# Two propagation products with LayerNorm: the extra row tiles on all eight array tiles, the main part in two halves

## The chip, the cores and the metric

The kernel runs on one core of one Trainium2 chip. The metric is the device time in microseconds (us) of one execution, as a median over runs. All data are fp32.

## The reference, cut to what matters

`x` is 5120 x 64, `adj` is a dense 5120 x 5120 matrix (104.9 MB in fp32). With `h = relu(layernorm(x))` the layer computes

```python
u = par_u[0] * par_u[1] * (diag_u[:, None] * h[:nu] @ W_u) + h[:nu]
i = par_i[0] * par_i[1] * (diag_i[:, None] * h[nu:] @ W_i) + h[nu:]
e = concatenate([u, i])
g = adj.T @ e            # 5120 x 64
y = adj @ g              # 5120 x 64
out = x + layernorm(y) * gamma + beta + h
```

Nearly all of the work is in the two products with `adj`: it is read once from memory and used twice on the chip.

## The kernel before, in words

`adj` is cut into 10 column blocks, called panels (k = 0 to 9), of 512 columns each. A panel has 40 row tiles of 128 rows; four row tiles make a group, so a panel is loaded in 10 DMAs of 1 MB (`load(k, g)`, g = 0 to 9). The tile `nat` holds two panels, so panel k+2 goes where panel k lay.

For a panel three things happen.

- **gather(k, g)** on TensorE (L426 to L435, the matmul at L432): `adj.T @ e` for this panel. Each of the 40 row tiles gives two matmuls of K = 128, N = 256, for the two halves of the 512 columns, into the accumulator `acc1[k % 2]` (half of PSUM bank 6 or 7).
- **The turn.** VectorE transposes every group of `nat` in place, in blocks of 32 x 32 (`turn`, L333), and the accumulator into `g_turn` (`turn_g`, L339). `turn_g(k)` stands after the first seven `turn(k, g)` and waits for the whole gather of the panel. ScalarE then copies `g_turn` in 16 small copies into `g_rep` (`spread_g`, L256). Each copy raises `g_ok`.
- **scatter(k, r)** on TensorE (L451 to L480): the panel's part of `adj @ g`. These matmuls have K = 32 and M = 64, so the array works as eight array tiles: four row quadrants q, two column halves c. A main block (L439) covers 16 row tiles in one matmul of N = 512, into bank q. The 8 first row tiles ("lo", the extra ones; 40 = 8 + 2 x 16) are covered by lo blocks (L446) of N = 256, where two quadrants share a bank (4 or 5). There are 128 main blocks and 64 lo blocks a panel. An fp32 matmul appears in the trace as two records, each with its own weight load.

The 20 rounds of a scatter: rounds 0 to 3 and 12 to 19 have one main block for each of the eight array tiles. Rounds 4 to 11 are mixed: four array tiles (two quadrants, both column halves) take a main block of N = 512, and the other four take two lo blocks of N = 256 each. As two quadrants share a bank for lo, rounds 8 to 11 wait by `lo_half` for the end of round 7. Round 11 raises `lo_done`, round 19 raises `p2_done`.

The order on TensorE from panel 1 on is written out: rounds 0 to 9 of panel k, gather(k+1, 0..9), rounds 10 to 19 of panel k. In the last panel eight small matmuls (L519) finish the lo rows between rounds 15 and 16.

The SyncE queue issues all loads in order. For panel k (k from 2 on), groups 0 and 1 wait for `lo_done` of panel k-2, and the groups 2 to 9 wait for its `p2_done`:

```python
for k in range(2, panels):
    sp.wait_ge(lo_done, k - 1)
    for g in range(groups):
        if GROUP * g == LO:
            sp.wait_ge(p2_done, k - 1)
        load(k, g)
```

After the last panel the sums are copied from PSUM (L265, L281, L398), centred and turned back by small matmuls (L511, L519), normalised on ScalarE and VectorE (`finish`) and stored.

Of the kernel before, what the change touches and what calls it, by code (L numbers as in the profile page):

```python
# [11 lines left out]
HALF = 64  # L12
Q = 32
QUADS = P // Q
SUB = 4
W = 512
BLOCKS = W // Q
OCT = BLOCKS // 2
WH = W // 2
GROUP = SUB  # L20
LO = 8
MAIN = 16
ROUNDS = 20
SPLIT = 10
PRE_GROUPS = [4, 4, 4, 4, 8, 8, 8]
PRE_MAX = max(PRE_GROUPS)
EPS = 1e-5
# [2 lines left out]
def gnn_kernel(nc, x, adj, w_u, diag_u, par_u, w_i, diag_i, par_i, gamma, beta, out):  # L30
    n, d = x.shape
    users = diag_u.shape[0]
    tiles = n // P
    user_tiles = users // P
    panels = n // W
    groups = tiles // GROUP
# [4 lines left out]
    last = panels - 1  # L41
# [5 lines left out]
    with ctx:  # L47
# [3 lines left out]
        def sem(name):  # L51
            return ctx.enter_context(nc.semaphore(name))
# [3 lines left out]
        nat = sb("nat", [P, 2, tiles, W])  # L56
# [3 lines left out]
        g_rep = sb("g_rep", [P, 2, BLOCKS, d])  # L60
# [32 lines left out]
        hT_lo = end_sb(LO * P).rearrange("p (t q a) -> p t q a", q=QUADS, a=Q)  # L93
# [2 lines left out]

        bank = [ctx.enter_context(nc.psum_tensor(f"bank{b}", [P, 512], F32)) for b in range(8)]
        h_main = bank[0:4]
        h_lo = bank[4:6]
        acc1 = [bank[6][:, 0:WH], bank[7][:, 0:WH]]  # L100
        e_ps = bank[7][:, :].rearrange("p (t c) -> p t c", c=d)

        OUT_TILES = [0, LO, LO + MAIN, LO + LO, LO + MAIN + LO]
# [27 lines left out]
        p1_done = sem("p1_done")  # L131
        g_turned = sem("g_turned")
        g_ok = sem("g_ok")
        turned = sem("turned")
        lo_half = sem("lo_half")
        lo_done = sem("lo_done")
        p2_done = sem("p2_done")
        hlo_ok = sem("hlo_ok")
        hA_ok = sem("hA_ok")
# [13 lines left out]
        def quad(q):  # L153
            return slice(Q * q, Q * (q + 1))

        def half(c):
            return slice(HALF * c, HALF * (c + 1))

        @block.sync
        def _(sp):  # L160
            def x_load(g):
                a, b = pre_at[g], pre_at[g + 1]
                sp.dma_start(x_sb[:, a:b, :].rearrange("p (s u) c -> p s u c", u=SUB),
                             x_v[:, a // SUB:b // SUB]).then_inc(x_in[g], 16)

            def load(k, g):
                src = adj[GROUP * P * g:GROUP * P * (g + 1), W * k:W * (k + 1)]
                dst = nat[:, k % 2, GROUP * g:GROUP * (g + 1), :]
                sp.dma_start(dst, src.rearrange("(p u) j -> p u j", u=SUB)).then_inc(loaded[k % 2][g], 16)  # L169

            x_load(0)
            for g in range(groups):
                load(0, g)
                if g + 1 < n_pre:
                    x_load(g + 1)
            for g in range(groups):
                load(1, g)
            for k in range(2, panels):
                sp.wait_ge(lo_done, k - 1)
                for g in range(groups):  # L180
                    if GROUP * g == LO:
                        sp.wait_ge(p2_done, k - 1)
                    load(k, g)
            for i, t in enumerate(OUT_TILES):
                sp.wait_ge(o_ok, i + 1)
                sp.dma_start(out_v[:, t // SUB:(t + LO) // SUB],
                             o_sb[:, i].rearrange("p (s u) c -> p s u c", u=SUB)).then_inc(stored, 16)
            sp.wait_ge(stored, 16 * len(OUT_TILES))
# [29 lines left out]
        def _(act):  # L218
# [42 lines left out]
                spread_g(k)  # L261

            act.wait_ge(lo_done, panels)
            for b in range(2):
                nc.scalar.copy(hT_lo[:, :, 2 * b:2 * b + 2, :].rearrange("p t q a -> p q t a"),  # L265
                               h_lo[b][:, :].rearrange("p (q t a) -> p q t a", q=2, a=Q)).then_inc(hlo_ok, 1)

            def square(i):
                act.wait_ge(d_done, i + 1)
# [19 lines left out]
        def _(dve):  # L289
# [38 lines left out]
                nc.vector.tensor_tensor(e, e, h_sb[:, g % 2, 0:size, :], ALU.add).then_inc(e_ok, 1)  # L328

            def turn(k, g):  # L330
                dve.wait_ge(p1_done, groups * k + g + 1)
                a = nat[:, k % 2, GROUP * g:GROUP * (g + 1), :].rearrange("p t j -> p (t j)")
                nc.vector.transpose(a, a).then_inc(turned, 1)  # L333

            def turn_g(k):
                dve.wait_ge(p1_done, groups * (k + 1))
                if k:
                    dve.wait_ge(g_ok, G_COPIES * k)
                nc.vector.transpose(g_turn[:], acc1[k % 2]).then_inc(g_turned, 1)  # L339

            def turn_pre(g):
                for a in range(pre_at[g] // GROUP, pre_at[g + 1] // GROUP):
# [23 lines left out]
            turn_g(0)  # L366
            turn_pre(n_pre - 1)
            for k in range(1, panels):
                for g in range(7):
                    turn(k, g)  # L370
                turn_g(k)
                for g in range(7, groups):
                    turn(k, g)

            def finish(i):
# [28 lines left out]
        def _(pe):  # L404
# [20 lines left out]

            def gather(k, g):  # L426
                pe.wait_ge(loaded[k % 2][g], 16 * (k // 2 + 1))
                if k >= 2 and g == 0:
                    pe.wait_ge(g_turned, k - 1)
                for t in range(GROUP * g, GROUP * (g + 1)):  # L430
                    for c in range(2):
                        i = nc.tensor.matmul(acc1[k % 2][half(c), :], e_sb[:, t, :],  # L432
                                             nat[:, k % 2, t, WH * c:WH * (c + 1)],
                                             start=(t == 0), stop=(t == tiles - 1))
                i.then_inc(p1_done, 1)  # L435

            def main_block(k, q, c, i):
                a = nat[quad(q), k % 2, LO + MAIN * c:LO + MAIN * (c + 1), quad(i)]
                return nc.tensor.matmul(h_main[q][half(c), :], g_rep[quad(q), k % 2, i, :], a,  # L439
                                        start=(k == 0 and i == 0), stop=(k == last and i == BLOCKS - 1),  # L440
                                        tile_position=(Q * q, HALF * c))

            def lo_block(k, q, c, i):
                a = nat[quad(q), k % 2, 0:LO, quad(i)]
                at = q % 2 * LO * Q
                return nc.tensor.matmul(h_lo[q // 2][half(c), at:at + LO * Q], g_rep[quad(q), k % 2, i, :], a,  # L446
                                        start=(k == 0 and i < 2 and q % 2 == 0),
                                        stop=(k == last and i >= BLOCKS - 2 and q % 2 == 1),
                                        tile_position=(Q * q, HALF * c), skip_group_check=True)

            def scatter(k, r):  # L451
                if r == 0:
                    pe.wait_ge(turned, groups * (k + 1))
                    pe.wait_ge(g_ok, G_COPIES * k + G_COPIES // 2)
                if r == 4:
                    if k:
                        pe.wait_ge(lo_done, k)
                    pe.wait_ge(g_ok, G_COPIES * (k + 1))
                if r == 8:
                    pe.wait_ge(lo_half, k + 1)  # L460
                if 4 <= r < 12:

                    odd = r // 8
                    for c in range(2):
                        for q in (1 - odd, 3 - odd):
                            main_block(k, q, c, 4 + r % 4)
                    for half_round in range(2):
                        for c in range(2):
                            for q in (odd, 2 + odd):
                                i = lo_block(k, q, c, 4 * (r % 4) + 2 * half_round + c)  # L470
                    if r == 7:
                        i.then_inc(lo_half, 1)
                    if r == 11:
                        i.then_inc(lo_done, 1)
                else:
                    for c in range(2):
                        for q in range(QUADS):
                            i = main_block(k, q, c, r if r < 4 else r - 4)
                    if r == ROUNDS - 1:
                        i.then_inc(p2_done, 1)  # L480

            pe.wait_ge(ident_ok, 1)
            pre_transpose(0)
# [1 line left out]
            for g in range(n_pre):  # L485
# [8 lines left out]
                    gather(0, a)  # L494
                if g + 2 < n_pre:
                    pre_transpose(g + 2)
            for g in range(groups):
                gather(1, g)
            for r in range(ROUNDS):
                scatter(0, r)  # L500
            for k in range(1, last):
                for r in range(SPLIT):
                    scatter(k, r)
                for g in range(groups):
                    gather(k + 1, g)
                for r in range(SPLIT, ROUNDS):
                    scatter(k, r)

            def rows_of(i, t):
                c = (OUT_TILES[i] - LO) // MAIN  # L510
                return nc.tensor.matmul(d_ps[i][:, t, :], hT[half(c), (OUT_TILES[i] - LO) % MAIN + t, :, :],  # L511
                                        cen2[half(c), :], start=True, stop=True)

            for r in range(16):
                scatter(last, r)
            pe.wait_ge(cen2_ok, 1)
            pe.wait_ge(hlo_ok, 2)
            for t in range(LO):
                i = nc.tensor.matmul(d_ps[0][:, t, :], hT_lo[:, t, :, :], cen2[:], start=True, stop=True)  # L519
            i.then_inc(d_done, 1)  # L520
            for r in range(16, ROUNDS):
                scatter(last, r)
            pe.wait_ge(hA_ok, 2)
            pe.wait_ge(hV_ok, 2)
            pe.wait_ge(g_ok, G_COPIES * panels)
# [28 lines left out]
```

## Time and profile before

| | |
|---|---|
| median of 3 runs | 432.18 us (431.0 to 432.58) |
| the profiled execution | 432.4 us, of it a span of 430.5 us from the first to the last instruction |
| PE (TensorE matmul) busy | 390.1 us, 91% |
| PE weight loads busy | 273.6 us, 64% |
| DVE (VectorE) busy | 268.3 us, 62% |
| ACT (ScalarE) busy | 79.6 us, 18% |
| mean granted TensorE clock | 0.974 |
| queue of the loads | 107.49 MB, 69.3% of 16 engines' time |

A busy share is an average over stages with different limits. Matmuls are pipelined, so a busy PE is not a PE at its peak; and a transfer that is busy 69% of the time can still be what every panel waits for. The chain of work that ended last, followed back from the end, tells which wait sets each stage.

### The profile page before, as it was taken

How to read it: one execution, taken by the hardware profiler on the slowest of the kernel's cores; microseconds unless marked ns; L12 is line 12 of the kernel's file. 1: busy time of each engine (PE TensorE's matmuls, PEld its weight loads, DVE VectorE, ACT ScalarE, POOL GpSimd, SP SyncE). 2: the span in 40 equal slices, each digit the busy share in tenths (PEclk: the TensorE clock that was granted, in tenths of full speed). 3: DMA queues.
4: the chain of work that ended last, by engine and by line, in shares of the span. 5: the costliest groups of instructions: out<-in, count | busy, mean ns of one | idle time of the engine just before them, and what ended most of it. 6: DMA issues, size and time to landing. Idle time of an engine off the chain costs nothing.

```text
span 430.5 us, 11988 instructions
## 1 busy us (share of the span) xinstructions
PE 390.1 (91%) x5640; PEld 273.6 (64%) x5640; DVE 268.3 (62%) x255; ACT 79.6 (18%) x192; POOL 18.5 (4%) x27
## 2 busy tenths in 40 slices
PE   2768999999999989999999999999899999999940
PEld 2445766687567647766766766776586577667730
DVE  2889999902970775199079349609825961990166
ACT  2112141500050005005002300500320050050130
POOL 4324200000000000000000000000000000000000
PEclk9896999999999999999999999999999999999995
DMA  7999990079929956993993897599299659900012
GB/s 211 365 381 387 387 356 0 3 240 376 360 89 313 390 195 215 392 367 119 336 387 146 296 390 293 197 322 390 88 340 386 239 200 379 386 18 3 2 50 73
DMA packets 57201, 108.37 MB, mean 252 GB/s; under 512 B 3360, under 2 KB 5920, under 8 KB 57152
## 3 DMA queue, kind: packets, MB, share of 16 engines
q1 hardware_dynamic: 55552, 107.49, 69.3%
q8 instruction: 44, 0.72, 0.7%
q10 hardware_dynamic: 1472, 0.05, 0.2%
q0 software_dynamic: 128, 0.07, 0.2%
q14 instruction: 5, 0.04, 0.0%
HBM read 106.29 MB, written 1.31 MB: 250 GB/s over the span
## 4 chain that ended last, share of the span: by engine, by line
PE 38%; DMA 27%; SPq 21%; DVE 10%; issue 2%; ACT 2%; DVEq 0%; ACTq 0%
DMA nat<-in_adj 27%; PE bank L439 22%; SPq L169 21%; PE bank L432 10%; PE bank L446 3%; DVE nat L333 2%; DVE e_sb L328 1%; PE bank L423 1%; DVE st L302 1%; DVE e_sb L326 1%; DVE h_sb L309 1%; DVE nat L388 1%; DVE nat L383 1%; DVE nat L393 1%; DVE mv L305 1%
## 5 line engine op out<-in xcount | busy, mean ns | idle before, releaser
L333 DVE STREAM_TRANSPOSE nat<-nat 128x2048 f32<-128x2048 f32 x100 | 221.7, 2276 | 111.6 <-PE bank L432 111.6
L432 PE MATMUL bank<-nat,e_sb 128*64 128x256 f32 x1600 | 185.2, 390 | 10.8 <-DMA nat<-in_adj 6.7
L439 PE MATMUL bank<-nat,g_rep 32*64 32x512 f32 x2560 | 178.9, 589 | 0.6
L432 PEld LDWEIGHTS bank<-nat,e_sb 128*64 128x64 f32 x1600 | 114.4, 140 | 78.6 <-DMA nat<-in_adj 13.7
L439 PEld LDWEIGHTS bank<-nat,g_rep 32*64 32x64 f32 x2560 | 111.2, 132 | 34.3 <-issue 6.5
L256 ACT COPY g_rep<-g_turn 32x256 f32<-32x256 f32 x160 | 64.4, 402 | 274.2 <-DVE g_turn L339 270.5
L446 PE MATMUL bank<-nat,g_rep 32*64 32x256 f32 x1280 | 83.6, 380 | 0.0
L446 PEld LDWEIGHTS bank<-nat,g_rep 32*64 32x64 f32 x1280 | 59.2, 131 | 8.7 <-issue 0.5
L379 DVE TENSOR_REDUCE ssq<-nat 128x8 f32<-128x512 f32 x5 | 3.4, 682 | 21.8 <-ACT nat L270 21.8
L410 PE MATMUL bank<-ident,h_sb 128*64 128x128 f32 x40 | 6.5, 304 | 10.8 <-DVE h_sb L316 10.8
L423 PEld LDWEIGHTS bank<-wts,hT 64*128 64x128 f32 x80 | 10.2, 201 | 4.5 <-issue 4.5
L423 PE MATMUL bank<-wts,hT 64*128 64x64 f32 x80 | 11.2, 290 | 1.5 <-ACT hT L233 1.5
L410 PEld LDWEIGHTS bank<-ident,h_sb 128*64 128x64 f32 x40 | 4.1, 119 | 12.5 <-issue 7.9
L339 DVE STREAM_TRANSPOSE g_turn<-bank 128x256 f32<-128x256 f32 x10 | 4.4, 441 | 10.5 <-PE bank L432 10.5
L233 ACT COPY hT<-bank 64x512 f32<-64x512 f32 x10 | 5.5, 579 | 15.1 <-PE bank L410 15.1
L214 POOL TENSOR_TENSOR x_sb<-x_sb,bet 128x256 f32<-128x256 f32 (+1 forms) x7 | 8.0, 1139 | 4.0 <-DMA bet<-in_L_gnn_ln_beta 3.6
L210 POOL TENSOR_TENSOR x_sb<-x_sb,h_sb 128x256 f32<-128x256 f32 (+1 forms) x7 | 6.7, 958 | 25.9 <-DVE h_sb L316 25.9
L302 DVE BATCH_NORM_STATS2 st<-x_sb 128x6 f32<-128x64 f32 x40 | 5.5, 204 | 2.9 <-DMA x_sb<-in_x 2.9
L328 DVE TENSOR_TENSOR e_sb<-e_sb,h_sb 128x256 f32<-128x256 f32 (+1 forms) x7 | 6.0, 853 | 0.2
L227 ACT ACTIVATE sd<-mv,eps 128x4 f32<-128x4 f32 (+1 forms) x7 | 2.1, 299 | 21.4 <-DVE h_sb L309 21.3
L511 PE MATMUL bank<-cen,nat 64*128 64x64 f32 x64 | 3.8, 273 | 1.8 <-ACT nat L281 1.8
L511 PEld LDWEIGHTS bank<-cen,nat 64*128 64x128 f32 x64 | 3.7, 188 | 2.6 <-ACT nat L281 2.6
(33 smaller groups left out, 45.5 us busy)
## 6 DMA issues: line engine op xcount, KB each, us to landing
nat<-in_adj SPq DMA_DIRECT2D x100, 1024.0 KB, 13.0
result<-nat SPq DMA_DIRECT2D x5, 256.0 KB, 2.1
x_sb<-in_x SPq DMA_DIRECT2D x3, 256.0 KB, 11.7
x_sb<-in_x SPq DMA_DIRECT2D x4, 128.0 KB, 9.0
gam<-in_L_gnn_ln_gamma POOLq DMA_DIRECT2D x1, 32.0 KB, 6.1
bet<-in_L_gnn_ln_beta POOLq DMA_DIRECT2D x1, 32.0 KB, 7.1
coef<-in_L_gnn_diag_u ACTq DMA_DIRECT2D x1, 8.0 KB, 2.3
wts<-in_L_gnn_W_u ACTq DMA_DIRECT2D x1, 16.0 KB, 4.6
```

What stands on the lines that cost most here:

```text
L169: sp.dma_start(dst, src.rearrange("(p u) j -> p u j", u=SUB)).then_inc(loaded[k % 2][g], 16)
L214: nc.gpsimd.tensor_tensor(rows, rows, bet[:].unsqueeze(1).broadcast_to([P, size, d]), ALU.add).then_inc(y_step, 1)
L256: nc.scalar.copy(g_rep[quad(q), k % 2, OCT * c:OCT * (c + 1), Q * a:Q * (a + 1)], g_turn[quad(2 * c + a), :].rearrange("p (s i) -> p s i", ...
L302: step(nc.vector.bn_stats(st1[:, t, :], rows[:, t, :]))
L328: nc.vector.tensor_tensor(e, e, h_sb[:, g % 2, 0:size, :], ALU.add).then_inc(e_ok, 1)
L333: nc.vector.transpose(a, a).then_inc(turned, 1)
L410: i = nc.tensor.transpose(hT1_bank(t), h_sb[:, g % 2, t, :], ident[:])
L423: i = nc.tensor.matmul(e_ps[:, t, :], hT1[:, t, :], w, start=True, stop=True)
L432: i = nc.tensor.matmul(acc1[k % 2][half(c), :], e_sb[:, t, :], nat[:, k % 2, t, WH * c:WH * (c + 1)], start=(t == 0), stop=(t == tiles - 1))
L439: return nc.tensor.matmul(h_main[q][half(c), :], g_rep[quad(q), k % 2, i, :], a, start=(k == 0 and i == 0), stop=(k == last and i == BLOCK ...
L446: return nc.tensor.matmul(h_lo[q // 2][half(c), at:at + LO * Q], g_rep[quad(q), k % 2, i, :], a, start=(k == 0 and i < 2 and q % 2 == 0), ...
L511: return nc.tensor.matmul(d_ps[i][:, t, :], hT[half(c), (OUT_TILES[i] - LO) % MAIN + t, :, :], cen2[half(c), :], start=True, stop=True)
```

## The change

The lo blocks no longer run beside main blocks. `scatter_lo(k)` runs all 64 of them in 8 steps, one for each of the eight array tiles, with a PSUM bank for each quadrant (banks 4 to 7, first half); it raises `lo_done`. The accumulators of the gather move to the second halves of banks 6 and 7. As a first matmul with `start=True` would clear flags for its whole bank, the gather from panel 2 on adds onto zeros that a new VectorE memset writes after `turn_g` (`acc_zero`).

The main part has matmuls of N = 256 instead of 512: `scatter(k, 0)` takes the first 8 of the 16 row tiles of each column half over all 16 blocks, `scatter(k, 1)` the other 8. The first raises `first_done`, the second `p2_done`. There are thus 256 main blocks a panel in place of 128.

The order on TensorE is now lo(k), scatter(k, 0), gather(k+1), scatter(k, 1). Groups are gathered, turned and loaded in the order 0, 1, 2, 3, 6, 7, 4, 5, 8, 9. Loads of panel k+2 are freed in three parts: two groups by `lo_done(k)`, four by `first_done(k)`, four by `p2_done(k)`.

```diff
+PART = MAIN // 2
+ORDER = (0, 1, 2, 3, 6, 7, 4, 5, 8, 9)
+FIRST = 6
+LO_STEPS = BLOCKS // 2
-        h_lo = bank[4:6]
-        acc1 = [bank[6][:, 0:WH], bank[7][:, 0:WH]]
+        h_lo = [b[:, 0:LO * Q] for b in bank[4:8]]
+        acc1 = [bank[6][:, WH:W], bank[7][:, WH:W]]
...
             for k in range(2, panels):
                 sp.wait_ge(lo_done, k - 1)
-                for g in range(groups):
-                    if GROUP * g == LO:
+                for i, g in enumerate(ORDER):
+                    if i == LO // GROUP:
+                        sp.wait_ge(first_done, k - 1)
+                    if i == FIRST:
                         sp.wait_ge(p2_done, k - 1)
                     load(k, g)
...
                 nc.vector.transpose(g_turn[:], acc1[k % 2]).then_inc(g_turned, 1)
+                dve.wait_ge(g_turned, k + 1)
+                nc.vector.memset(acc1[k % 2], 0.0).then_inc(acc_zero, 1)
...
-                for g in range(7):
+                for g in ORDER[0:7]:
                     turn(k, g)
                 turn_g(k)
-                for g in range(7, groups):
+                for g in ORDER[7:]:
                     turn(k, g)
...
+            def main_block(k, q, c, part, i):
+                at = LO + MAIN * c + PART * part
+                a = nat[quad(q), k % 2, at:at + PART, quad(i)]
+                return nc.tensor.matmul(h_main[q][half(c), PART * Q * part:PART * Q * (part + 1)],
+                                        g_rep[quad(q), k % 2, i, :], a, ...
...
+            def scatter_lo(k):
+                pe.wait_ge(turned, groups * k + LO // GROUP)
+                pe.wait_ge(g_ok, G_COPIES * (k + 1))
+
+                pe.wait_ge(acc_zero, max(k + 1, 2))
+                for r in range(LO_STEPS):
                     for c in range(2):
                         for q in range(QUADS):
+                            i = lo_block(k, q, c, 2 * r + c)
+                i.then_inc(lo_done, 1)
+
+            def scatter(k, part):
+                pe.wait_ge(turned, groups * k + (groups if part or k == 0 else FIRST))
+                for s in range(BLOCKS):
+                    if s == 0 and part == 0:
+                        pe.wait_ge(g_ok, G_COPIES * k + G_COPIES // 2)
+                    if s == OCT and part == 0:
+                        pe.wait_ge(g_ok, G_COPIES * (k + 1))
+                    for c in range(2):
+                        for q in range(QUADS):
+                            i = main_block(k, q, c, part, s)
+                i.then_inc(p2_done if part else first_done, 1)
...
-            for r in range(ROUNDS):
-                scatter(0, r)
+            scatter(0, 0)
+            scatter(0, 1)
+            scatter_lo(0)
             for k in range(1, last):
-                for r in range(SPLIT):
-                    scatter(k, r)
-                for g in range(groups):
+                scatter_lo(k)
+                scatter(k, 0)
+                for g in ORDER:
                     gather(k + 1, g)
-                for r in range(SPLIT, ROUNDS):
-                    scatter(k, r)
+                scatter(k, 1)
...
-            for r in range(16):
-                scatter(last, r)
+            scatter_lo(last)
+            scatter(last, 0)
             pe.wait_ge(cen2_ok, 1)
-            pe.wait_ge(hlo_ok, 2)
+            pe.wait_ge(hlo_ok, QUADS)
...
-            for r in range(16, ROUNDS):
-                scatter(last, r)
+            scatter(last, 1)
```

ScalarE copies the lo sums at the end in four pieces, one for each bank, instead of two.

## Rows read from the trace of the kernel before

**Rows 1.** Chain that ended last, panels 3 and 4: start us, duration us, what.
```profile
217.72 13.96 DMA nat<-in_adj
...
231.73 1.95 PE bank L432 x16
...
242.75 0.54 SPq L169
...
253.88 14.24 DMA nat<-in_adj
...
268.16 1.95 PE bank L432 x16
270.11 0.38 PE bank L439
```
**Rows 2.** Busy time by stretch, gathers (odd lines) and scatters of panels 4 and 5.
```profile
core 0: us, PE busy (x) PEld busy (x) DVE busy (x) ACT busy (x) POOL busy (x), PEclk, DMA share, GB/s
215.56:233.61 18.05, 17.64 (x163) 11.31 (x161) 15.47 (x7) 0.00 (x0) 0.00 (x0) 1.00 0.84 310
233.61:251.99 18.38, 18.32 (x387) 14.15 (x385) 7.03 (x4) 6.44 (x16) 0.00 (x0) 1.00 0.77 271
```
**Rows 3.** The same view, the slowest gather (panel 2) and the last (panel 9).
```profile
102.95:122.67 19.72, 18.08 (x163) 11.13 (x161) 15.47 (x7) 0.00 (x0) 0.00 (x0) 1.00 0.79 293
...
362.50:380.89 18.39, 17.79 (x164) 11.23 (x161) 15.47 (x7) 0.00 (x0) 0.00 (x0) 1.00 0.83 307
```
**Rows 4.** Timeline: start us, us, engine, line, operation, count, idle before: one gather and what follows.
```profile
215.56 15.76 PE L432 MATMUL bank<-nat,e_sb 128*64 128x256 f32 x144
217.56 15.47 DVE L333 STREAM_TRANSPOSE nat<-nat 128x2048 f32<-128x2048 f32 x7 [13.23 <-PE bank L432]
...
233.73 0.45 DVE L339 STREAM_TRANSPOSE g_turn<-bank 128x256 f32<-128x256 f32 x1 [0.70 <-PE bank L432]
...
234.21 6.80 ACT L256 COPY g_rep<-g_turn 32x256 f32<-32x256 f32 x16 [29.62 <-DVE g_turn L339]
```
**Rows 5.** Timeline of PE in the mixed rounds 4 to 7 of panel 4.
```profile
247.46 0.41 PE L446 MATMUL bank<-nat,g_rep 32*64 32x256 f32 x4
...
247.89 0.41 PE L446 MATMUL bank<-nat,g_rep 32*64 32x256 f32 x4
...
248.11 0.41 PE L446 MATMUL bank<-nat,g_rep 32*64 32x256 f32 x4
...
248.32 0.41 PE L446 MATMUL bank<-nat,g_rep 32*64 32x256 f32 x4
```
**Rows 6.** Timeline, rounds 8 and 9 of panel 4, weight loads too.
```profile
249.85 0.15 PEld L439 LDWEIGHTS bank<-nat,g_rep 32*64 32x64 f32 x4 [0.51 <-PE bank L446]
249.85 0.66 PE L439 MATMUL bank<-nat,g_rep 32*64 32x512 f32 x4
...
250.33 0.61 PE L439 MATMUL bank<-nat,g_rep 32*64 32x512 f32 x4
...
250.76 0.61 PE L439 MATMUL bank<-nat,g_rep 32*64 32x512 f32 x4
```
**Rows 7.** Chain that ended last, from the first gathers to panel 2.
```profile
75.48 3.62 PE bank L439 x64
...
86.78 6.91 PE bank L439 x119
...
93.71 0.54 SPq L169
...
106.75 14.00 DMA nat<-in_adj
120.75 0.04 issue
120.79 1.95 PE bank L432 x16
```
**Rows 8.** Page, part 2: load rate in 40 slices of 10.8 us.
```profile
GB/s 211 365 381 387 387 356 0 3 240 376 360 89 313 390 195 215 392 367 119 336 387 146 296 390 293 197 322 390 88 340 386 239 200 379 386 18 3 2 50 73
```
**Rows 9.** Chain that ended last, the end of the kernel.
```profile
404.50 1.93 PE bank L519 x16
406.42 3.70 PE bank L439 x64
410.15 1.08 ACT nat L281 x2
411.23 0.59 issue
411.82 2.02 PE bank L511 x32
```
**Rows 10.** Timeline of VectorE at the end.
```profile
410.44 1.28 DVE L398 COPY nat<-bank 128x512 f32<-128x512 f32 x2
```
**Rows 11.** Page, part 5: costliest groups, with the mean ns of one.
```profile
L439 PEld LDWEIGHTS bank<-nat,g_rep 32*64 32x64 f32 x2560 | 111.2, 132 | 34.3 <-issue 6.5
```

More of the change, by code:

```diff
@@ L22 @@
 MAIN = 16
-ROUNDS = 20
-SPLIT = 10
+PART = MAIN // 2
+ORDER = (0, 1, 2, 3, 6, 7, 4, 5, 8, 9)
+FIRST = 6
+LO_STEPS = BLOCKS // 2
 PRE_GROUPS = [4, 4, 4, 4, 8, 8, 8]
@@ L134, in gnn_kernel @@
         turned = sem("turned")
-        lo_half = sem("lo_half")
+        acc_zero = sem("acc_zero")
         lo_done = sem("lo_done")
+        first_done = sem("first_done")
         p2_done = sem("p2_done")
@@ L263, in _ @@
             act.wait_ge(lo_done, panels)
-            for b in range(2):
-                nc.scalar.copy(hT_lo[:, :, 2 * b:2 * b + 2, :].rearrange("p t q a -> p q t a"),
-                               h_lo[b][:, :].rearrange("p (q t a) -> p q t a", q=2, a=Q)).then_inc(hlo_ok, 1)
+            for q in range(QUADS):
+                nc.scalar.copy(hT_lo[:, :, q, :], h_lo[q].rearrange("p (t a) -> p t a", a=Q)).then_inc(hlo_ok, 1)
             def square(i):
@@ L330, in turn @@
             def turn(k, g):
-                dve.wait_ge(p1_done, groups * k + g + 1)
+                at = g if k == 0 else ORDER.index(g)
+                dve.wait_ge(p1_done, groups * k + at + 1)
                 a = nat[:, k % 2, GROUP * g:GROUP * (g + 1), :].rearrange("p t j -> p (t j)")
@@ L427, in gather @@
                 pe.wait_ge(loaded[k % 2][g], 16 * (k // 2 + 1))
-                if k >= 2 and g == 0:
-                    pe.wait_ge(g_turned, k - 1)
+                if k >= 2 and g == ORDER[0]:
+                    pe.wait_ge(acc_zero, k - 1)
                 for t in range(GROUP * g, GROUP * (g + 1)):
@@ L433, in gather @@
                                              nat[:, k % 2, t, WH * c:WH * (c + 1)],
-                                             start=(t == 0), stop=(t == tiles - 1))
+                                             start=(k < 2 and t == 0), stop=(g == ORDER[-1] and t % GROUP == GROUP - 1),
+                                             skip_group_check=True)
                 i.then_inc(p1_done, 1)
[L437 to L441, printed above, removed]
+            def main_block(k, q, c, part, i):
+                at = LO + MAIN * c + PART * part
+                a = nat[quad(q), k % 2, at:at + PART, quad(i)]
+                return nc.tensor.matmul(h_main[q][half(c), PART * Q * part:PART * Q * (part + 1)],
+                                        g_rep[quad(q), k % 2, i, :], a,
+                                        start=(k == 0 and i == 0 and part == 0),
+                                        stop=(k == last and i == BLOCKS - 1 and part == 1),
+                                        tile_position=(Q * q, HALF * c), skip_group_check=True)
@@ L443, in lo_block @@
             def lo_block(k, q, c, i):
                 a = nat[quad(q), k % 2, 0:LO, quad(i)]
[L445 to L448, printed above, removed]
+                return nc.tensor.matmul(h_lo[q][half(c), :], g_rep[quad(q), k % 2, i, :], a,
+                                        start=(k == 0 and i < 2), stop=(k == last and i >= BLOCKS - 2),
@@ L449, in lo_block @@
                                         tile_position=(Q * q, HALF * c), skip_group_check=True)
[L451 to L475, printed above, removed]
+            def scatter_lo(k):
[3 more added lines that the diff above has]
+                for r in range(LO_STEPS):
@@ L476, in scatter @@
                     for c in range(2):
                         for q in range(QUADS):
-                            i = main_block(k, q, c, r if r < 4 else r - 4)
-                    if r == ROUNDS - 1:
-                        i.then_inc(p2_done, 1)
+                            i = lo_block(k, q, c, 2 * r + c)
[8 more added lines that the diff above has]
+                    for c in range(2):
+                        for q in range(QUADS):
+                            i = main_block(k, q, c, part, s)
+                i.then_inc(p2_done if part else first_done, 1)
@@ L496, in _ @@
                     pre_transpose(g + 2)
-            for g in range(groups):
+            for g in ORDER:
                 gather(1, g)
-            for r in range(ROUNDS):
-                scatter(0, r)
+            scatter(0, 0)
+            scatter(0, 1)
+            scatter_lo(0)
             for k in range(1, last):
-                for r in range(SPLIT):
-                    scatter(k, r)
-                for g in range(groups):
+                scatter_lo(k)
+                scatter(k, 0)
+                for g in ORDER:
                     gather(k + 1, g)
-                for r in range(SPLIT, ROUNDS):
-                    scatter(k, r)
+                scatter(k, 1)
             def rows_of(i, t):
```

## The prediction, made before the change was run

> **What bounds the kernel now.** I read the chain that ended last first, because the page has PE busy for 91% of the span and the load queue for 69%, and neither says who waits for whom. In a steady panel the chain is a ring [rows 1]: the last scatter round of a panel ends, SyncE issues at 242.75 the eight loads that waited for it, the last of them lands at 268.12, its group is gathered in 1.95 us, and the ten scatter rounds behind it lead to the next release. The ring from one last group to the next (231.73 to 268.16) is 36.43 us. So the loads set the end of every gather, though PE has hardly any idle time. Next I cut PE's time at the starts of gather and scatter [rows 2, 3]. A scatter between two gathers takes 18.38 us. A gather takes 18.05 us in panels 4 and 5, 19.72 us in panel 2 and 18.39 us in panel 9. In eight such windows (panels 2 to 9) the gathers sum to 149.3 us. The granted clock is 1.00 in all of them, the 2.4 GHz level.
>
> How long is a gather that waits for nothing? In panel 4, 144 matmul records run without a stall in 15.76 us [rows 4]; less one duration of 0.38 us, that is 107.6 ns from start to start. For 160 records it is 17.2 us, and with the turnover to the scatter (the last sixteen start at 231.73 and the scatter at 233.61, 0.16 us more than 16 x 107.6 ns) 17.4 us. So 149.3 - 8 x 17.4, some 10 us, is waiting for loads.
>
> **What the scatter must cost.** On an array tile, N = 256 matmuls follow each other every 0.215 to 0.216 us (from 247.46 to 247.89 in two steps, then 248.11 and 248.32) [rows 5], and N = 512 matmuls every 0.43 us (250.33, 250.76) [rows 6]. In units of 0.2156 us a scatter is 80 units before (20 rounds of 4) and 80 after (lo 16, two halves of 32), or 17.25 us. What stands above it in the 18.38 us goes away, but for the turnovers: the wait for `lo_half`, with PE idle for 0.51 us in front of round 8 [rows 6], and the skew where rounds change between mixed and plain. I keep 0.15 us for the turnovers, so 17.4 us after and a saving of 1.0 us a panel.
>
> **Can eight array tiles take N = 256?** This is the price that no row shows outright. After, 640 records have to start in 17.25 us, one pair of weight load and matmul every 27 ns. Before, a mixed round has 12 pairs in 0.43 us, 36 ns each, the most that was sustained, while at the release of a wait four weight loads start within 0.02 us (0.15 us less one duration of 0.13), about 7 ns each [rows 6, 11]. So the spacing lies between 7 and 36 ns as far as issue goes. I take 27 ns, set by the array tiles: in the mixed rounds both column halves of two quadrants already run N = 256 back to back at 0.216 us, with their weight loads hidden [rows 5], and 36 ns is what the long matmuls beside them allow, no limit of issue that shows. Two records of N = 256 take 0.431 us and one of N = 512 takes 0.43 us, so the second weight load of a halved main block costs nothing that shows.
>
> The Trainium skill ("TensorE: Matmul & The Clock Gate", What overlaps and what doesn't) says that a weight load overlaps running matmuls only if the row group differs. Both column halves share a row group, so by that rule part of each load would lie bare. The trace speaks against it [rows 5]: if a load of 0.13 us lay bare, two matmuls of N = 256 could not take the time of one of N = 512.
>
> **The new wait.** `scatter_lo(k)` needs all 16 copies of `g_ok`; before, rounds 10 to 19 gave them cover. The gather of a panel ends, `turn_g` takes 0.45 us from 233.73, and the copies end at 241.01, which is 7.40 us after the scatter began at 233.61 [rows 2, 4]. In that time PE now has `scatter(k-1, 1)` alone, 32 units and 0.05 us, 6.95 us. PE idles for 0.45 us, and with the semaphore and the refilling of the array I take 0.55 us a panel. Bounds: 0 if the copies start earlier, 0.9 us if `turn_g` slips. It does not slip through the turns: the seventh ends at 217.56 + 15.47 = 233.03, and an unstalled gather of the same start ends at 233.05. Behind the waiting instruction stands the whole of lo, scatter(k, 0) and the next gather, so it counts in full.
>
> The memset is a VectorE pass over 128 x 256 in PSUM, between the nearest rows of 0.1 us (nothing but its start) and 0.45 us (the transpose of the same tile) [rows 4]. It lies behind `turn_g` and delays only the last three turns, which end some 8 us after the gather, while their reader (`scatter(k, 1)`) comes 35 us after it and the gather that wants the zeros 18 us after. I cost it at nothing; without that cover it would be 0.45 us a panel.
>
> **The loads.** Count from the end of panel k's last half. The four loads that it frees land in 2.4 us to the first bytes, four times 2.7 us (1.05 MB at 387 GB/s [rows 8]) and a straggler of up to 1.7 us: 15 us. They are wanted seventh to tenth: 0.6 + 3.5 + 6.9 + 0.2 us until gather(k+2) begins, and 10.3 us for its first six groups, 21.5 us for the first and 26.6 for the last. The other six are freed a gather earlier. So at least 11 us of slack, and PE alone sets the period: 17.4 + 17.4 + 0.55 = 35.4 us. SyncE's queue stays in the order in which PE frees things, with one exception.
>
> **The start.** All loads of panel 2 stand behind `lo_done` of panel 0, and lo(0) now comes last. Before, the eight loads of groups 2 to 9 are issued at 93.71 and the last lands at 120.75, 27.0 us; groups 0 and 1 went ahead, at the end of round 11, at 86.78 [rows 7]. After, lo(0) ends at 75.48 + 80 x 0.2156 + 0.2 = 92.9, all ten are issued then, and two more groups are 5.4 us: 92.9 + 27.0 + 5.4 = 125.3. In other panels eight loads take 25.4 us (242.75 to 268.12), so 123.7 to 125.3; I take 124.7. The gather then ends at 124.7 + 1.9 = 126.6 against 122.67, a loss of 3.9 us. PE is at that gather at about 103.2 (128 units from 75.48) and so is not what decides. For panel 3 the loads run on without a pause and the slack is as above.
>
> **The sum**, against the profiled span of 430.5 us. The end of gather(9) is at 380.89 before, and at 126.6 + 7 x 35.4 = 374.4 after. From there, before, it is 29.2 us to the end of the main part at 410.1 (406.42 + 3.70) [rows 3, 9]. After: 7.5 us until lo may start (the wait included), 48 units and 0.05 us = 10.4, the L519 matmuls with their turnover 2.2 us [rows 9], 32 units and the last duration 7.1: 27.2 us. The tail was 20.4 us. VectorE's two copies began at 410.44 because the work on the lo rows was still in front of them [rows 10]; this now has 6.9 us of matmuls over it instead of 3.7, so the copies begin 0.3 us earlier: 20.1 us. 374.4 + 27.2 + 20.1 = 421.7 us of span. The profiled execution has 1.9 us around its span and lies 0.2 us over the median: 421.7 + 1.9 = 423.6, less 0.2 and, for turnovers cut fine nine times, plus 0.5: 423.9 us.
>
> **The rivals.**
>
> *Eight array tiles do not keep up with N = 256* (slower). The place is each of the 640 pairs a panel, 6400 in all. The gain of 8.3 us is used up at 1.3 ns a pair, so it decides from 28.3 ns on. At the 36 ns that the trace has sustained it costs 6400 x 9 ns = 57 us and gives 481 us; at half of that, 452 us. For it: no row shows 27 ns, and mixed rounds show skew. Against: both halves of a quadrant run so already, and the burst at a release is four times as fast. Chance 0.09.
>
> *Weight loads lie bare* (slower). An array tile has 80 loads a panel instead of 48. 32 x 0.132 us [rows 11] is 4.2 us a panel, 42 us in all: 466 us. The mixed rounds speak against it [rows 5]. This is the skill's row-group rule. Chance 0.03.
>
> *The loads stay the bound* (no change). If the three parts did not free loads in time, the 10 us of waiting would stay and the time be 434 us. It decides only when the slack of 11 us is gone. Chance 0.03.
>
> *The handover costs more.* If lo waits for 1.5 us instead of 0.55 (copies later, array slow to fill), 8 x 0.95 us makes it 431.5 us. Chance 0.05.
>
> The forecast has 0.80. A result within 0.5% of before (430.0 to 434.3 us) is about what a measurement of this kernel can't tell from no change; the third and fourth rival, less a little, fall there: 0.07. Slower is 0.12 with a hundredth of strays, faster 0.81. For the range I take the forecast's own bounds: all of the handover hidden gives 423.9 - 4.4 = 419.5; a handover of 0.9 us (+2.8) and the late landing of panel 2 (+0.6), with two gathers that still wait (+1), give 428.3. I write 420 to 428.5, and leave the slow rivals out.
>
> **What would show it.** Matmul starts on an array tile 0.216 us apart in lo and both halves; a stretch of lo and scatter(k, 0) of 10.4 us. An idle of about 0.5 us on PE before L446 put down to ScalarE's copies, in panels 2 to 9. No wait for loads from panel 3 on, gathers of 17.4 us, and a chain on PE and ACT instead of on loads. Gather(2) ending near 126.6. The prediction is wrong if the pairs space out beyond 28 ns, if gathers still end on a load, or if ScalarE's copies stretch.

## The result, and the profile after

The changed kernel takes 473.97 us (median of 4 runs, 470.47 to 477.61) against 432.38 us before (4 runs, 431.0 to 433.99). The run of 477.61 us was in the chip's slower state and is left out of the ratio, which is 1.093 (95% interval 1.085 to 1.102), so the changed kernel is 9.3% slower. The forecast was 423.9 us. The profiled execution took 470.47 us, with a span of 468.6 us.

The page of the kernel before, its instruction queue (packets, MB, share of 16 engines' time) and the shares of its chain:

```profile
q8 instruction: 44, 0.72, 0.7%
...
PE 38%; DMA 27%; SPq 21%; DVE 10%; issue 2%; ACT 2%; DVEq 0%; ACTq 0%
```

The page of the changed kernel, its first line, the clock in 40 slices, the instruction queue and the chain:

```profile
span 468.6 us, 17121 instructions
...
PEclk9978999999999999999999989999997999899975
...
q8 instruction: 64, 1.05, 0.9%
...
PE 73%; DVE 9%; issue 9%; SPq 4%; DMA 3%; ACT 1%; DVEq 0%; ACTq 0%
```

Two things differ from before in kind. The loads are nearly gone from the chain (DMA 3% instead of 27%, their issue SPq 4% instead of 21%), as the forecast had it. In their place stands "issue", 9% of the span, which is time in which the engine waited for nothing that the profile shows. The waits view (us in total, times, longest us) says where:

```profile
PE bank L450 <- issue: 35.4, 16, 3.3
```

L450 is the main block (L439 before), L441 the gather and L458 the lo block. PE stood idle in front of it 16 times, for 35.4 us in all and up to 3.3 us at once. The chain through one panel shows the pattern (start us, duration us, what); it is the stretch that answers to [rows 1]:

```profile
195.82 15.97 PE bank L441 x148
211.79 7.09 PE bank L450 x256
218.88 0.35 issue
219.23 3.71 PE bank L458 x128
222.95 1.69 PE bank L450 x54
224.63 1.22 issue
225.86 3.71 PE bank L450 x128
229.57 2.48 issue
232.05 3.60 PE bank L450 x74
```

The half behind the gather (256 records) takes 7.09 us and lo (128 records) 3.71 us, each with its last duration: both run at the 27 ns a pair that the forecast took. Then `scatter(k, 0)`, the same 256 records, runs 54, stops for 1.2 us, runs exactly 128, stops for 2.5 us, and runs the rest. From 225.86 to 232.05 is 6.2 us for 128 pairs of weight load and matmul, 256 instructions. Of the seven such distances in stretches with two stops, six are 6.2 us and one is 7.0 us. Busy time by stretch, `scatter(k, 0)` of panels 2 to 8 (columns as in [rows 2]):

```profile
139.81:153.03 13.22, 7.98 (x264) 6.80 (x261) 0.00 (x0) 0.00 (x0) 0.00 (x0) 1.00 1.05 389
181.44:194.35 12.91, 7.97 (x266) 6.10 (x250) 0.00 (x0) 0.00 (x0) 0.00 (x0) 1.00 1.05 390
222.75:235.63 12.88, 9.18 (x266) 7.53 (x250) 0.00 (x0) 0.00 (x0) 0.00 (x0) 0.90 1.05 391
264.46:278.65 14.19, 9.65 (x266) 6.78 (x250) 0.00 (x0) 0.00 (x0) 0.00 (x0) 0.88 1.05 388
307.05:319.64 12.59, 7.94 (x266) 6.71 (x250) 0.00 (x0) 0.00 (x0) 0.00 (x0) 1.00 1.05 390
348.04:361.26 13.22, 10.69 (x266) 7.25 (x250) 0.00 (x0) 0.00 (x0) 0.00 (x0) 0.74 1.05 391
389.67:402.75 13.08, 8.73 (x266) 7.30 (x250) 0.00 (x0) 0.00 (x0) 0.00 (x0) 0.91 0.73 272
...
sum 92.09, PE 62.13 PEld 48.46 DVE 0.00 ACT 0.00 POOL 0.00; mean PE 8.88 PEld 6.92 DVE 0.00 ACT 0.00 POOL 0.00
```

Seven stretches sum to 92.1 us; at the 7.1 us of the unhindered half they would be 49.7 us, so 42.4 us are lost here. The stops themselves make 30.0 us of it. In four of the seven the granted clock fell to 1.2 GHz for a part (mean 0.74 to 0.91): in the third it is 1.00 up to 233, just after the stop that ends at 232.05, and 0.50 from 234 to 236.5. The last pieces of these four, 435 records in all, took 20.1 us where 27 ns each gives 11.7, so some 8 us of the 42.4 go with the lower clock. The other three have stops too and kept 1.00. Another 3.9 us went in the half behind gather(2), which alone of these halves has a load stream under it (125.17 to 135.98, 10.8 us instead of 6.95). Together that is 46.3 us; the distance between the forecast and the profiled execution is 46.6 us (470.5 less 423.9). Smaller misses of both signs, named below, nearly cancel.

What stands beside the stops is the last pair of columns: the DMA engines are busy all the time, at 388 to 391 GB/s, but for the last stretch, whose loads end during its second stop. The same trace has the reverse case. The two halves and lo of panel 0 (chain), and `scatter(9, 0)` (busy time by stretch), run with no load under way:

```profile
74.57 14.00 PE bank L450 x512
88.57 3.54 PE bank L458 x128
```

```profile
431.84:439.30 7.46, 7.44 (x257) 5.41 (x242) 0.00 (x0) 1.20 (x4) 0.00 (x0) 1.00 0.02 4
```

Here 640 records in a row, 1280 instructions, run in 17.5 us at 27 ns each without a stop, and the 256 of panel 9 run without one too.

### The profile page after: what moved, and what is told of

Read it like the earlier page. It is cut to its first block, busy times and chain, and to the rows that moved or that the text cites. A ratio compares the mean times of both kernels' runs of the same rounds, so it can differ in the third digit from the quotient of the medians.

```text
span 468.6 us, 17121 instructions
## 1 busy us (share of the span) xinstructions
PE 399.8 (85%) x8200; PEld 298.0 (64%) x8200; DVE 270.6 (58%) x265; ACT 79.7 (17%) x194; POOL 18.4 (4%) x27
## 3 DMA queue, kind: packets, MB, share of 16 engines
q8 instruction: 64, 1.05, 0.9%
## 4 chain that ended last, share of the span: by engine, by line
PE 73%; DVE 9%; issue 9%; SPq 4%; DMA 3%; ACT 1%; DVEq 0%; ACTq 0%
PE bank L441 33%; PE bank L450 31%; PE bank L458 7%; SPq L174 4%; DMA nat<-in_adj 3%; DVE nat L340 2%; PE bank L432 1%; DVE e_sb L334 1%; DVE st L308 1%; DVE e_sb L332 1%; DVE h_sb L315 1%; DVE nat L397 1%; DVE nat L392 1%; DVE nat L402 1%; DVE mv L311 1%
## 5 line engine op out<-in xcount | busy, mean ns | idle before, releaser
L450 PE MATMUL bank<-nat,g_rep 32*64 32x256 f32 x5120 | 159.2, 392 | 35.5 <-issue 35.4
L441 PE MATMUL bank<-nat,e_sb 128*64 128x256 f32 x1600 | 182.7, 389 | 3.6 <-DVE e_sb L334 3.2
L450 PEld LDWEIGHTS bank<-nat,g_rep 32*64 32x64 f32 x5120 | 128.4, 137 | 62.0 <-issue 48.4
L441 PEld LDWEIGHTS bank<-nat,e_sb 128*64 128x64 f32 x1600 | 115.5, 140 | 68.8 <-issue 8.5
L458 PE MATMUL bank<-nat,g_rep 32*64 32x256 f32 x1280 | 37.4, 376 | 2.7 <-issue 2.7
L458 PEld LDWEIGHTS bank<-nat,g_rep 32*64 32x64 f32 x1280 | 32.3, 131 | 7.2 <-issue 6.1
L419 PE MATMUL bank<-ident,h_sb 128*64 128x128 f32 x40 | 6.5, 306 | 10.8 <-DVE h_sb L322 10.8
L514 PE MATMUL bank<-cen,nat 64*128 64x64 f32 x64 | 5.6, 350 | 1.5 <-ACT nat L287 1.5
L514 PEld LDWEIGHTS bank<-cen,nat 64*128 64x128 f32 x64 | 5.4, 261 | 1.9 <-ACT nat L287 1.9
## 6 DMA issues: line engine op xcount, KB each, us to landing
x_sb<-in_x SPq DMA_DIRECT2D x3, 256.0 KB, 11.7
```

Source lines behind the costliest of these rows:

```text
L419: i = nc.tensor.transpose(hT1_bank(t), h_sb[:, g % 2, t, :], ident[:])
L450: return nc.tensor.matmul(h_main[q][half(c), PART * Q * part:PART * Q * (part + 1)], g_rep[quad(q), k % 2, i, :], a, start=(k == 0 and i = ...
L458: return nc.tensor.matmul(h_lo[q][half(c), :], g_rep[quad(q), k % 2, i, :], a, start=(k == 0 and i < 2), stop=(k == last and i >= BLOCKS - 2),
```

## The experiments

The theory after the result, A: TensorE's instructions do not come fast enough. They are fetched from memory in pieces. The page counts 64 packets and 1.05 MB on the instruction queue, 16.4 KB each. TensorE's 8200 weight loads and 8200 matmuls, in pieces of 256, are 64 pieces too (5640 of each before, 44 pieces), and 128 pairs are one piece. While loads run, such a piece takes 6.2 us, and eight array tiles at N = 256 use it up in 3.45 us. The rivals: B, TensorE itself cannot keep eight tiles at N = 256 going for long; C, the new order and the three parts of the loads are at fault, not the short matmuls. Experiments with one run only are marked; where a kernel was run four times, its times lie within some 1.5% of each other.

**Take the loads away.** The changed kernel without the loads of panels 2 to 9, so that its sums are of other data:

```diff
-            for k in range(2, panels):
-                sp.wait_ge(lo_done, k - 1)
...
-                    load(k, g)
...
-                pe.wait_ge(loaded[k % 2][g], 16 * (k // 2 + 1))
+                if k < 2:
+                    pe.wait_ge(loaded[k][g], 16)
```

> The changed kernel without the loads of panels 2 to 9: the gathers use what already lies in the panel buffers, so the sums are of other data; all matmuls, transposes and copies stay. Theory A (instructions come too slowly to TensorE while loads run): the idle stretches of 1 to 3 us put down to issue in scatter(k, 0) vanish in all panels, the clock stays at 1.00 between 60 and 400 us, a panel takes 35.4 us from gather to gather and the time is 418 us, plus or minus 3. Theory B (eight array tiles with N = 256 run into a limit of TensorE itself after some hundred matmuls): the idle stretches stay and the time is 460 us or more.

Measured: 419.32 us in one run. The chain shows lo (L451), the half ahead of the gather (L443) and the gather without a stop:

```profile
199.44 3.70 PE bank L451 x128
203.14 7.00 PE bank L443 x256
210.13 5.97 PE bank L434 x53
```

All 8200 matmul records are there, and B falls: the eight tiles keep going at N = 256. The idle time left in front of lo (3.0 us over eight panels) is the new wait for the copies. It also bears out the forecast's arithmetic of TensorE: 418 us was expected.

**One part alone: the halves.** The kernel before, each main block as two matmuls of N = 256, all else as before:

```diff
-            def main_block(k, q, c, i):
-                a = nat[quad(q), k % 2, LO + MAIN * c:LO + MAIN * (c + 1), quad(i)]
+            def main_block(k, q, c, i, p):
+                a = nat[quad(q), k % 2, LO + MAIN * c + PART * p:LO + MAIN * c + PART * (p + 1), quad(i)]
...
+                    for p in range(2):
+                        for c in range(2):
+                            for q in range(QUADS):
+                                i = main_block(k, q, c, r if r < 4 else r - 4, p)
```

> The kernel before with one part of the change alone: each main block as two matmuls of N = 256, in the same rounds; order, loads, lo blocks as before. Theory A: while loads run, 256 instructions take some 6.2 us to come, so the rounds after the release of the loads stall; 440 to 465 us, with idle stretches put down to issue about every 128 matmul records. Rival C (the new order and the three parts of the loads cause the loss, not the short matmuls): 431 to 436 us.

Measured: 485.64 us in one run, worse than the whole change and 20 us over the top of what I expected of A. The stops are there, in front of main blocks (L440) and of lo blocks (L448), 39.8 us in all (this is the waits view):

```profile
PE bank L440 <- issue: 29.2, 19, 3.2
...
PE bank L448 <- issue: 10.6, 4, 3.6
```

C falls as the main cause: the order and the loads are those of before, and the loss is there. My bound was low because I counted on stops in the rounds after the release of the loads alone. In this order loads run under rounds on both sides of a gather: in one panel the chain has a stop of 1.6 us behind the gather (at 182.25) and one of 3.0 us ahead of the next (at 192.04).

**The other part alone: lo on eight tiles, main blocks of N = 512.** And the same with the first half of lo waiting for only 8 copies:

```diff
             def scatter(k, part):
-                pe.wait_ge(turned, groups * k + (groups if part or k == 0 else FIRST))
-                for s in range(BLOCKS):
+                pe.wait_ge(turned, groups * (k + 1))
+                pe.wait_ge(g_ok, G_COPIES * k + (G_COPIES if part else G_COPIES // 2))
+                for s in range(OCT * part, OCT * (part + 1)):
...
             def scatter_lo(k):
-                pe.wait_ge(g_ok, G_COPIES * (k + 1))
+                pe.wait_ge(g_ok, G_COPIES * k + G_COPIES // 2)
                 for r in range(LO_STEPS):
+                    if r == LO_STEPS // 2:
+                        pe.wait_ge(g_ok, G_COPIES * (k + 1))
```

The last hunk is in the second of the two kernels only.

> The other part alone: lo blocks on all eight array tiles ahead of the main part, main blocks of N = 512 again, blocks 0 to 7 before and 8 to 15 behind the gather, loads freed in two parts as before. Theory A: 128 pairs of N = 512 last 6.9 us, longer than the 6.2 us of a fetch of 256 instructions, so no stalls but perhaps one in lo; the array runs as I had worked out: 419.6 us, 416 to 424. Theory B or C: the order and eight tiles for lo keep their stalls, 445 us or more.

> As e3, but the first half of lo waits for the first 8 copies of g_ok only. Theory A: the idle of 0.5 us in front of lo goes too, 416.3 us (413 to 421), unless the ring of loads (25.4 us for eight loads, 1.9 us, 6.95 us) is as long as PE's own 34.9 us a panel; then equal to e3. Theory B or C: as e3.

Measured: 424.39 us for the first (ratio to before 0.981, interval 0.975 to 0.988, so whether it gains 2% is unclear; 419.6 had been expected, 424 at most) and 415.69 us for the second (0.963, 0.959 to 0.968). The second is 3.7% faster than before and the best of all; 416.3 had been expected. A whole panel of it, with no idle stretch in the chain and a period of 34.8 us:

```profile
139.06 17.42 PE bank L437 x160
156.48 7.05 PE bank L445 x128
163.53 3.45 PE bank L451 x128
166.99 6.91 PE bank L445 x128
173.90 2.30 PE bank L437 x19
```

Its loads run at full rate under the blocks behind `lo` (393 GB/s from 167.0 to 173.9), and 128 pairs of N = 512 last 6.9 us, longer than the 6.2 us of a fetch. The first of the two still had short stops behind lo in three panels (52 records, 0.3 us of idle, then a slow start):

```profile
202.99 3.71 PE bank L451 x128
206.70 3.39 PE bank L445 x52
210.09 0.26 issue
210.35 4.54 PE bank L445 x76
```

The two differ by 8.7 us. The wait lengthens a panel by 0.6 us (18.03 us of scatter against 17.42), which in eight panels is some 5 us of it. The rest goes with such stops, which the version without the wait did not show. Why it did not is open.

**Where the short matmuls stand.** The best version, with N = 256 in blocks 8 to 15 (behind the gather) or in blocks 0 to 7 (ahead of it). The instruction counts are equal.

```diff
+                pieces = [(0, PART), (PART, MAIN)] if part == 1 else [(0, MAIN)]
                 for s in range(OCT * part, OCT * (part + 1)):
+                    for first, end in pieces:
```

> The version with lo early (one run before this: 415.7 us), with the main blocks 8 to 15 as two matmuls of N = 256 each. They run behind the gather, when hardly any load is under way. Theory A (instruction fetches are slow only while loads run): no new stall behind the gather, and at most a short one at the start of the next lo, because the fetched stock is smaller; 414 to 422 us. Theory B (a limit of the array or of issue): the same loss as for blocks 0 to 7, 435 us or more.

> The same version with the main blocks 0 to 7 as two matmuls of N = 256 each instead. They run ahead of the gather, while the loads run at full rate. The number of instructions is that of the run with blocks 8 to 15 cut. Theory A: stalls of several us a panel in these blocks, as in the changed kernel, 440 to 470 us. Theory B: the same time as with blocks 8 to 15 cut.

Measured, one run each: 428.86 us behind the gather and 462.45 us ahead of it. In the waits view, first behind, then ahead:

```profile
PE bank L445 <- issue: 7.2, 5, 1.8
```

```profile
PE bank L445 <- issue: 29.5, 14, 3.3
```

The same number of instructions costs 34 us more where the loads run. From gather(2) on, the 256 short records behind a gather went through in one piece, but the time was 7 us over my range. Two of the five stops lie in the scatters before gather(2), and three in the long blocks ahead of a later gather. That the short records had used up what was fetched explains the latter, and was not tested.

**Move the loads instead.** The changed kernel, with SyncE holding the last four loads of a panel and the first six of the next until `scatter(k-1, 0)` is done, so that they run under the gather and what follows it; then the same with lo's first half early, as above:

```diff
-                for i, g in enumerate(ORDER):
-                    if i == LO // GROUP:
-                        sp.wait_ge(first_done, k - 1)
+                sp.wait_ge(first_done, k - 1)
+                for i, g in enumerate(ORDER):
                     if i == FIRST:
                         sp.wait_ge(p2_done, k - 1)
+                        sp.wait_ge(first_done, k)
```

> The changed kernel with all its short matmuls, bytes and instructions; only SyncE's waits differ: the last four loads of panel k and the first six of panel k+1 are all issued when scatter(k-1, 0) is done, so the loads run under the gather (few instructions) and the half behind it, and are over by the time of the next scatter(k, 0). Theory A (instructions come slowly only while loads run, and some 500 lie in stock): the stalls in scatter(k, 0) are gone but for short ones, 420 to 435 us. Rivals (a limit of the array, or of the eight-tile order): 465 to 478 us as before.

> The same with the first half of lo waiting for the first 8 copies of g_ok only. Theory A: the wait of 0.5 us in front of lo goes in eight panels too, 4 us less than the run with the loads in the gather, 416 to 431 us. If fetched instructions are what is short, the time won is spent in later stalls instead and the two are equal.

Measured: 462.99 us (ratio 1.072, 1.067 to 1.078) and 461.75 us (1.068, 1.062 to 1.074). Both lie 28 us or more over what I expected. The stops did leave `scatter(k, 0)`, as expected; that they would come back elsewhere was not. The chain of the first:

```profile
249.21 4.47 PE bank L450 x150
253.68 1.67 issue
255.35 3.04 PE bank L450 x101
...
259.06 2.62 issue
261.68 4.66 PE bank L458 x102
...
266.56 6.91 PE bank L450 x253
```

`scatter(k, 0)` is whole again (6.91 us). The stops are now where the loads are, in the half behind the gather (12.9 us in all) and in lo (13.6 us). I had taken some 500 instructions to be in stock; here 150 records, 300 instructions, ran before the first stop. And an earlier start of lo brings nothing clear of the noise (461.75 against 462.99 us), as the second expectation said for the case that fetched instructions are what is short.

**The fetch by itself.** The changed kernel without loads from panel 2 on, main blocks of N = 128 (sums of other data again), so that the array uses instructions faster than in any other run:

```diff
-                at = LO + MAIN * c + PART * part
-                a = nat[quad(q), k % 2, at:at + PART, quad(i)]
+                at = LO + MAIN * c + 4 * part
+                a = nat[quad(q), k % 2, at:at + 4, quad(i)]
```

> The changed kernel without the loads of panels 2 to 9 (sums of other data) and with main blocks of N = 128, four for each block of before, so that a panel's scatter has 1152 matmul records; without stalls 256 instructions would run in 1.8 us. It measures the fetch when nothing else moves. Theory A: a fetch of 256 instructions takes between 1.1 us (its transfer) and 3.4 us (what the run without loads went through unhindered); at 2.5 us the scatter would take 9 x 2.5 = 22.5 us instead of 17.3 and the time be some 460 us; at 1.8 us or less, 420 us. No rival gives less than 418.

Measured: 549.75 us in one run, far over the 460 us that my 2.5 us a fetch gave. From the chain, and from the view of the DMA queues between 241 and 275.2 us:

```profile
244.45 2.08 PE bank L443 x124
246.54 1.65 issue
248.18 2.08 PE bank L443 x124
...
266.07 2.10 PE bank L443 x122
268.17 1.36 issue
```

```profile
q8 instruction: 10, 0.16, 2.0%
```

Runs of 128 pairs (a few records are missing in the view) start 3.4 to 3.7 us apart, and ten pieces are fetched in 34 us. So even with nothing else under way 256 instructions take some 3.5 us. A stage of N = 256 on eight tiles uses them up in 3.45 us: it has hardly any reserve. This also answers a fourth rival, that the loads hold TensorE up in another way, at its own reads for instance: stops after 128 pairs come here with no load at all, and the pairs between two stops kept their pace under loads (3.71 us for 128).

**Two loads in flight.** The changed kernel, each load waiting until the last but one has landed:

```diff
+                    kk, gg = queue[-2]
+                    sp.wait_ge(loaded[kk % 2][gg], 16 * (kk // 2 + 1))
                     load(k, g)
+                    queue.append((k, g))
```

> The changed kernel with a wait in SyncE's queue, so that no load from panel 2 on is issued before the last but one has landed: two loads are under way at most, instead of four or more. Theory A1 (a fetch waits behind all bytes that the loads have queued): fetches get faster, the stalls shrink, 440 to 460 us. Theory A2 (fetch and loads share each DMA engine in turns, whatever is queued): fetches stay at 6.2 us while loads run, 465 to 478 us.

Measured: 461.37 us in one run. The time is between the two expectations, 9 us less than the profiled execution of the changed kernel. The chain of the same place as above:

```profile
223.94 1.69 PE bank L454 x54
225.63 1.66 issue
227.28 3.71 PE bank L454 x128
231.00 1.11 issue
232.11 2.39 PE bank L454 x74
```

The distance from 227.28 to 232.11 is 4.8 us instead of 6.2, though the stop ahead of it is longer (1.66 us instead of 1.22). But the load stream now has dips (353 GB/s on average there against 390), so less queued and less running cannot be told apart. That the fetch waits behind queued bytes is not shown.

## Why the prediction was wrong

- **The step that failed** is "Can eight array tiles take N = 256?", in the words "36 ns is what the long matmuls beside them allow, no limit of issue that shows". The array and the issue do take 27 ns a pair: 7.09 us for 256 records in the result, and 419.3 us for the kernel without loads. What was short was the supply of instructions, a term that the sum put at nothing. At 27 ns a pair, 256 instructions last 3.45 us. They come in 6.2 us while loads run and in 3.5 us when none do. I priced the burst at a release and the steady mixed rounds, both of which can live on instructions already fetched. The mixed rounds use 256 instructions in 4.6 us, but only for some 3.5 us at a time (rounds 4 to 7); the plain ones of N = 512 in 6.9 us, just over the fetch. (The 12 pairs in 0.43 us are half a mixed round, not a whole one; the 36 ns are right.) By these numbers the kernel before was already close to the limit, and its page already had 44 packets of 16.4 KB on a queue that I never put beside the scatter's pace.
- **The slow rival** had the right place and, by accident, a good size: "Eight array tiles do not keep up with N = 256", 452 us at half the way and 481 us at the whole, at a chance of 0.09. Its mechanism was another (a slower spacing of every pair). In the trace the pairs keep their 27 ns at full clock and stop after 128.
- **The loads**, right. "No wait for loads from panel 3 on": the chain has none, and gather(2) ended at 125.2 against the forecast 126.6 (3.9 us lost at the start were forecast, 2.5 measured).
- **The new wait**, right in size: lo starts 7.44 us after the half in front of it (211.79 to 219.23), where 7.5 was forecast. The profile puts the idle time to "issue" and not, as forecast, to ScalarE's copies; but in the next panel the last copy ends at 260.84 and lo's first weight load starts at 260.92, and in the version with N = 512 the idle time was gone with the wait for 8 copies. That it could be removed by waiting for 8 copies first, I had not seen; there it helped.
- **The memset**, right: 0.27 us behind `turn_g`, between the bounds of 0.1 and 0.45, and nobody waits for it.
- **Weight loads lying bare**, rightly dismissed: a half's 256 records and their loads take 7.09 us. The clock, which I took as 1.00 throughout, fell in four of the seven stretches above, each time behind a stop.
- **The sum** from the last gather to the end: 27.7 us (420.66 to 448.4) for 27.2, and a tail of 20.2 us for 20.1.

The Trainium skill ("Runtime: NRT & Kernel Launch", Instruction fetch mechanics) says that each engine's instruction memory is refilled in 16 KiB blocks, 256 instructions, through a DMA queue of the sequencer's own. The traces agree: 16.4 KB a packet, and stops after 128 pairs. The same section of the Trainium skill holds that the fetch stays hidden because dispatch is slower than refilling. Here the opposite was measured, and decides: 256 instructions were used in 3.45 us, while a block took some 3.5 us without loads and 6.2 us under them.

## What to carry to other kernels

A better order at no more instructions (lo on all eight tiles, its first half waiting for half of the copies, N = 512 kept) gave 3.7% here, where freeing buffers in three parts at the price of 2560 more matmul records lost 9.3%.

## What the runs showed of the hardware that was not expected

- A piece of 256 instructions for TensorE came every 6.2 us under loads of 390 GB/s (once 7.0 us), and every 3.4 to 3.7 us with no load running (N = 128, 549.75 us).
- With the loads moved under the gather (462.99 us), 300 to 490 instructions (150 to 244 records) ran behind gathers 3 to 8 before the first stop, with loads under way all the time. That lies between one and two pieces of 256, as if at most two were in stock; this was not tested.
- Eight array tiles ran N = 256 fp32 matmuls, each with its own weight load, at 27 ns from start to start for 256 records in a row, and for 640 in a row in panel 0.
- Behind stops of 1 to 3 us the granted clock fell in some panels (0.74 over 13.2 us at worst) and not in others (1.00 in three of seven).
